# Gates of two column groups between the inverse's halves, the second LN in two parts on ScalarE, and the way up by column groups

## The diff under test

- TensorE's order: the front transposes of sample `n` go ahead of the last tile of the way down, and gates 0 and 1 go between the inverse's halves. Gates 2, 3 and 4 follow the output, then come the back transposes, gate 5, and the way up in groups 0 to 1, 2 to 3 and 4 to 7, with the transposes of `v` and the first half of the spectrum between them.
- The way up takes a column group for both row halves at once, 708 columns in two banks, with two such pairs of banks. SiLU, the high part and the low part handle 708 columns at a time, and the buffer `full` has two of them; it shares memory with `h1t`.
- The second LN works in two parts, tiles 0 to 3 and 4 to 5. Its reciprocal root comes in three parts from GpSimd, and the tiles are scaled on ScalarE instead of VectorE.
- Both parts of `vt` come from VectorE, where the high part came from ScalarE.
- GpSimd adds the output bias only behind the product; the way down's first tile waits for the low parts one by one.
- Banks are numbered anew; plain renumbering is left out below.

```diff
+        full = full_all[:, 0:4 * CH].rearrange("p (b c t) -> p b c t", b=2, c=2)
+        h1t = full_all[:, 3 * CH:3 * CH + 2 * NPATCH].rearrange("p (k t) -> p k t", k=2)
...
             def up(c, lo, hi):
-                for u in range(lo, hi):
-                    ch, m = u // 8, u % 8
-                    pe.wait_ge(s.zt_done, 3 * c + (3 if u >= 2 else 2))
-                    if u == 3 and c:
+                for m in range(lo, hi):
+                    if m == 0:
+
+                        pe.wait_ge(s.zt_done, 3 * c + 3)
+                    if m == 1 and c:
 
                         pe.wait_ge(s.out_rows_done, 3 * (c - 1) + 3)
-                    if u >= 4:
-                        pe.wait_ge(s.f1_done, 16 * c + u - 3)
-                    for k in range(2):
-                        for wp, xq in PARTS:
-                            o = mm(bk[:, up_bank(u), 0:CH], fc1[:, wp, k, m * 128:(m + 1) * 128],
-                                   zt[:, xq, k, ch * CH:(ch + 1) * CH],
-                                   start=(k == 0 and (wp, xq) == PARTS[0]), stop=(k == 1 and (wp, xq) == PARTS[-1]))
+                    if m >= 2:
+                        pe.wait_ge(s.f1_done, 8 * c + m - 1)
+                    for ch in range(2):
+                        for k in range(2):
+                            for wp, xq in PARTS:
+                                o = mm(bk[:, up_banks(m), 0:CH][:, ch, :], fc1[:, wp, k, m * 128:(m + 1) * 128],
+                                       zt[:, xq, k, ch * CH:(ch + 1) * CH],
+                                       start=(k == 0 and (wp, xq) == PARTS[0]),
+                                       stop=(k == 1 and (wp, xq) == PARTS[-1]))
                     o.then_inc(s.f1_ready, 1)
...
             def down(c, t):
                 j = t // 2
                 if t == 4:
                     pe.wait_ge(s.fc2_split, 2)
-                    pe.wait_ge(s.at_lo, 16 * c + 16)
 
                     if c + 1 < B:
                         pe.wait_ge(s.vf_done, 6 * (c + 1) + 4)
                 for k in range(8):
-                    u = 8 * (t // 3) + k
-                    at = (at_high(u), at_low(u))
+                    if t == 4:
+                        pe.wait_ge(s.at_lo, 8 * c + k + 1)
+                    at = (at_high(k), at_low(k))
                     for ap, wq in PARTS:
                         o = mm(bk[0:T, DOWN_BANK[j], (t % 2) * D:(t % 2 + 1) * D],
-                               at[ap][:, (t % 3) * T:(t % 3 + 1) * T], fc2[:, wq, k, :],
+                               at[ap][:, t // 3, (t % 3) * T:(t % 3 + 1) * T], fc2[:, wq, k, :],
                                start=(k == 0 and (ap, wq) == PARTS[0]), stop=(k == 7 and (ap, wq) == PARTS[-1]))
                 if t in (5, 2, 1):
                     o.then_inc(s.f2_ready, 1)
...
-                    for t in (5, 3, 2, 0, 1):
+                    for t in (5, 3, 2, 0):
                         down(c, t)
+                if n < B:
+                    turn_front(n)
+                if i:
+                    down(c, 1)
+
                 inverse(i, 0)
-
+                if n < B:
+                    gates(n, 0)
+                    gates(n, 1)
                 inverse(i, 1)
-                if n < B:
-                    turn_front(n)
                 output(i)
                 if n < B:
-                    for g in range(4):
+                    for g in (2, 3, 4):
                         gates(n, g)
+                turn_back(i)
+                if n < B:
+                    gates(n, 5)
                 if i == 0:
                     pe.wait_ge(s.fc1_fold, 3)
                     pe.wait_ge(s.fc1_split, 2)
-                turn_back(i)
-                if n < B:
-                    gates(n, 4)
                 up(i, 0, 2)
                 if n < B:
-                    gates(n, 5)
-                up(i, 2, 8)
-                if n < B:
                     turn_v(n)
-                up(i, 8, 16)
+                up(i, 2, 4)
                 if n < B:
                     spectrum_v(n, 0)
+                up(i, 4, 8)
+                if n < B:
                     spectrum_v(n, 1)
...
+            def apply2(c, lo, hi):
+                act.wait_ge(s.nb2_done, 2 * c + 1 + (lo > 0))
+
+                if c + 1 < B:
+                    act.wait_ge(s.xt_ready, 3 * (c + 1) + 3)
+                for t in range(lo, hi):
+                    A(ln[:, t, :], hb[c % 2][:, t, :], ACT.Identity, scale=rs2[:, 1, t:t + 1], bias=nb2[:, t:t + 1]
+                      ).then_inc(s.ln2_done, 1)
+
...
-                    A(full[:, u % 3, :], bank, ACT.Silu, bias=fb1[:, u % 8:u % 8 + 1])
-                    A(at_high(u), bank, ACT.Silu, bias=fb1[:, u % 8:u % 8 + 1]).then_inc(s.f1_done, 1)
...
+                    A(full[:, m % 2, :, :], bank, ACT.Silu, bias=fb1[:, m:m + 1])
+                    A(at_high(m), bank, ACT.Silu, bias=fb1[:, m:m + 1]).then_inc(s.f1_done, 1)
...
-                    for g in range(4):
+                    for g in range(3):
                         last_tap(n, g)
+                apply2(i, 0, 4)
+                if n < B:
+                    last_tap(n, 3)
+                apply2(i, 4, NT)
+                if n < B:
+                    last_tap(n, 4)
...
                 zt_high(i)
                 if n < B:
-                    last_tap(n, 4)
+                    last_tap(n, 5)
                 silu(i, 0, 2)
-                if n < B:
-                    last_tap(n, 5)
-                silu(i, 2, 8)
-                residue(i)
-                if n < B:
-                    vt_high(n)
-                silu(i, 8, 16)
-                if n < B:
-                    spectrum_v(n)
+                residue(i, 0, 2)
+                silu(i, 2, 4)
+                residue(i, 2, NT)
+                if n < B:
+                    spectrum_v(n, 0)
+                silu(i, 4, 8)
+                if n < B:
+                    spectrum_v(n, 1)
...
-                gate_y(i)
                 if n < B:
                     xt_low(n)
-                residual(i)
-                norm2(i)
-                if n < B:
                     taps(n, 0)
                     taps(n, 1)
-                apply2(i)
+                gate_y(i)
+                residual(i, 0)
+                residual(i, 1)
+                spread2(i, 0)
+                residual(i, 2)
+                spread2(i, 1)
+                spread2(i, 2)
+                shift2(i, 0)
                 if n < B:
                     taps(n, 2)
+                shift2(i, 1)
+                if n < B:
                     taps(n, 3)
                 zt_low(i)
                 coefficients(i)
                 if n < B:
                     taps(n, 4)
                     taps(n, 5)
-                    vt_low(n)
+                    vt_split(n)
...
             def add_out_bias(i):
 
                 pool.wait_ge(s.ln1_done, 6 * i + 6)
+                pool.wait_ge(s.pw_done, 28 * (i + 1))
                 g.tensor_tensor(hb[i % 2], hb[i % 2], bc(bout, 1, NT), ALU.add).then_inc(s.h_bias_done, 1)
...
             def low_part(c, lo, hi):
-                for u in range(lo, hi):
-                    pool.wait_ge(s.f1_done, 16 * c + u + 1)
-                    g.tensor_tensor(at_low(u), full[:, u % 3, :], at_high(u).bitcast(F32), ALU.subtract
+                for m in range(lo, hi):
+                    pool.wait_ge(s.f1_done, 8 * c + m + 1)
+                    g.tensor_tensor(at_low(m), full[:, m % 2, :, :], at_high(m).bitcast(F32), ALU.subtract
                                     ).then_inc(s.at_lo, 1)
...
-                root2(i)
+                add_out_bias(i)
                 if n < B:
                     v_times_x1(n, 0)
+                for part in range(3):
+                    root2(i, part)
+                if n < B:
                     v_times_x1(n, 1)
-                low_part(i, 0, 8)
+                low_part(i, 0, 4)
                 add_down_bias(i)
-                low_part(i, 8, 16)
+                low_part(i, 4, 8)
```

More of the change, by code:

```diff
@@ L56, with up_banks @@
 PAIR_AT = {2: 1, 1: 2, 0: 3}
-DOWN_BANK = {2: 5, 1: 6, 0: 7}
-def up_bank(u):
-    return (0, 1, 2, 7)[u % 4]
+DOWN_BANK = {2: 4, 1: 5, 0: 7}
+ROW_BANK = (0, 1, 6)
+KRAW_BANK = (4, 5, 7, 4, 5, 7)
+def up_banks(m):
+    return slice(0, 2) if m % 2 == 0 else slice(6, 8)
 def bc(ap, axis, n):
@@ L161, in __init__ @@
         self.rs2_done = sem("rs2_done")
+        self.nb2_done = sem("nb2_done")
         self.ln2_done = sem("ln2_done")
@@ L209, in program @@
         ln = sb("ln", [T, NT, D])
-        with nc.sbuf_tensor("at0", [128, 2, 8, CH], F32R) as at0:
+        with nc.sbuf_tensor("at0", [128, 2, 4, 2, CH], F32R) as at0:
             pass
@@ L219, in program @@
         xt = sb("xt", [128, 2, 2, L + 2], F32R)
-        with nc.sbuf_tensor("at1_hi", [128, 8, CH], F32R) as at1_hi:
+        with nc.sbuf_tensor("at1_hi", [128, 4, 2, CH], F32R) as at1_hi:
             pass
@@ L237, in program @@
```

(157 more changed lines are left out.)

21 lines of the change are left out of this document (9 added, 12 removed).

## The computation

```python
h = concat([silu(patches @ W1 + b1) @ W2 + b2, concat([emb[ids], stft_feat @ proj.T + b])], axis=1)
x = layernorm(h)                                        # first LN
x0, x1, v = split(short_conv(x @ W_in + b_in), 3)       # the gates: 6 groups of 128 columns, 3 taps
v = causal_fft_conv(v * x1, filter) + filter_bias       # spectrum, product, inverse
h = h + (v * x0) @ W_out + b_out
z = layernorm(h)                                        # second LN
z = layernorm_affine(z)                                 # the FFN's own LN
h_out = z_residual + 0.5 * (silu(z @ fc1 + fb1) @ fc2 + fb2)   # way up to 1024 columns, way down
```

## Where the time went without the edit

| What | Value |
|---|---|
| Median of 3 runs | 796.69 us (795.99 to 799.03) |
| Profiled execution: time, and its span | 800.17 us, 798.4 us |
| PE busy, share of the span | 713.2 us, 89% |
| DVE busy | 542.6 us, 68% |
| ACT busy | 312.4 us, 39% |
| POOL busy | 243.7 us, 31% |
| PE at the way up (L532) waiting for `at_hi` of ACT | 13.2 us |
| PE at the gates (L464) waiting for `uc` of DVE | 17.5 us |
| PE at the last way down (L549) waiting for `at_lo` of POOL | 3.4 us |
| Mean granted TensorE clock | 0.955 |

### Its profile

How to read it: one execution, slowest core, us unless ns; L and a number is a source line. 1 busy time by engine, 2 the same in 40 slices (tenths; PEclk the granted TensorE clock), 3 DMA queues, 4 the chain that set the end, 5 groups by cost and what they waited for, 6 DMA issues and landing times.

```text
span 798.4 us, 11087 instructions
## 1 busy us (share of the span) xinstructions
PE 713.2 (89%) x4400; PEld 661.8 (83%) x4400; DVE 542.6 (68%) x914; ACT 312.4 (39%) x584; POOL 243.7 (31%) x185
## 2 busy tenths in 40 slices
PE   7868883989998999899998999999989998999668
PEld 5757773888997899789988898889988997998668
DVE  7884679764968397946784696739683879458401
ACT  1304331267124922284127612581249213840270
POOL 0302121545013702262224402360137022630270
PEclk9977986899999999999999999999999999999799
DMA  8700003000110011001000010001100010000001
GB/s 217 237 9 1 0 13 130 1 1 1 41 34 2 1 38 37 0 1 38 24 13 1 3 49 24 1 1 38 36 1 1 1 33 5 0 2 27 11 1 37
DMA packets 10077, 22.19 MB, mean 28 GB/s; under 512 B 855, under 2 KB 6851, under 8 KB 9386
## 3 DMA queue, kind: packets, MB, share of 16 engines
q1 hardware_dynamic: 9660, 20.22, 8.3%
q10 hardware_dynamic: 366, 1.27, 0.6%
HBM read 15.66 MB, written 5.80 MB: 27 GB/s over the span
## 4 chain that ended last, share of the span: by engine, by line
PE 63%; DVE 22%; ACT 5%; POOL 5%; issue 3%; DMA 1%; POOLq 0%; SPq 0%; ACTq 0%
PE banks L549 15%; PE banks L532 9%; PE banks L497 9%; PE banks L400 8%; PE banks L464 7%; PE banks L511 5%; DVE uc L1025 3%; DVE uc L1022 3%; DVE ln L989 3%; POOL res L1211 3%; PE banks L414 3%; POOL at_lo L1220 2%; ACT res L778 2%; PE banks L438 2%; PE banks L430 2%
## 5 line engine op out<-in xcount | busy, mean ns | idle before, releaser
L532 PE MATMUL banks<-zt,fc 128*128 128x354 f32 x768 | 134.3, 330 | 16.6 <-ACT at_hi L772 13.2
L532 PEld LDWEIGHTS banks<-zt,fc 128*128 128x128 f32 x768 | 125.9, 191 | 22.1 <-issue 17.4
L464 PE MATMUL banks<-xt,win 128*128 128x356 f32 x576 | 111.7, 351 | 18.9 <-DVE uc L1025 17.5
L464 PEld LDWEIGHTS banks<-xt,win 128*128 128x128 f32 x576 | 102.7, 204 | 24.5 <-DVE uc L1025 22.3
L734 ACT ACTIVATE uc<-banks,gbias,small 128x708 f32<-128x708 f32 x48 | 45.2, 941 | 122.2 <-PE banks L464 122.2
L400 PE MATMUL banks<-vt,dft 118*118 118x512 f32 (+1 forms) x432 | 82.4, 352 | 3.7 <-DVE vt L856 3.7
L400 PEld LDWEIGHTS banks<-vt,dft 118*118 118x118 f32 x432 | 68.9, 189 | 16.4 <-DVE vt L856 3.8
L771 ACT ACTIVATE full<-banks,small 128x354 f32<-128x354 f32 x128 | 72.5, 566 | 13.5 <-PE banks L532 10.5
L549 PE MATMUL banks<-fc,at_hi 128*118 128x256 f32 x384 | 71.1, 287 | 3.4 <-POOL at_lo L1220 3.4
L1220 POOL TENSOR_TENSOR at<-full,at 128x354 fp32r<-128x354 f32 x64 | 57.3, 900 | 40.0 <-ACT at L772 39.4
L549 PE MATMUL banks<-fc,at 128*118 128x256 f32 x576 | 69.2, 280 | 0.0
(11 more groups left out here) (156 smaller groups left out, 1292.2 us busy)
## 6 DMA issues: line engine op xcount, KB each, us to landing
out<-res SPq DMA_DIRECT2D x21, 236.0 KB
xp<-in_x SPq DMA_DIRECT2D x8, 588.0 KB, 4.6
setup<-in_fc_q SPq DMA_DIRECT2D x2, 1024.0 KB, 6.3
setup<-in_fc_scales SPq DMA_DIRECT2D x2, 1024.0 KB, 8.5
proj<-in_proj SPq DMA_DIRECT2D x2, 635.2 KB, 15.7
ids<-in_ids SPq DMA_DIRECT2D x8, 128.0 KB, 4.3
w<-in_w SPq DMA_DIRECT2D x1, 768.0 KB, 12.3
vf<-in_win SPq DMA_DIRECT2D x1, 768.0 KB, 18.5
```

Source lines behind the costliest of these rows:

```text
L464: o = mm(bk[:, gate_banks(g) + c, 0:CH + 2], win[:, wp, k, m * 128:(m + 1) * 128], xt[:, xq, k, c * CH:c * CH + CH + 2], start=(k == 0 and ...
L532: o = mm(bk[:, up_bank(u), 0:CH], fc1[:, wp, k, m * 128:(m + 1) * 128], zt[:, xq, k, ch * CH:(ch + 1) * CH], start=(k == 0 and (wp, xq) == ...
```

## Expected

TensorE was taken to set the pace. Per sample 4.7 us won against 7.0 lost: 2.3 slower in six samples, 14 us; first sample 2 more, last way down about 5 back: 797 + 11 = 808 us, between 785 and 824.

## Measured

Run time went up by 1.9%.

The changed kernel took 812.8 us (median of 4 runs, 810.8 to 813.59) against 797.01 us for the kernel before: a ratio of 1.019, 95% interval 1.0174 to 1.0206. The forecast was 808 us, slower.

The account below looks back on a forecast made before the run.

Parts of the forecast that it names:

- a loss of 2.3 us a turn in six turns: Whole kernel: 7.0 us lost against 4.7 won makes each of six samples about 2.3 us slower, 14 us.
- Won between the gates and the end of the way up: TensorE, gates to end of way up: some 7 us of small waits a sample, 2.3 remain, 4.7 won.
- Lost at the front transposes: TensorE ahead of the moved front transposes: 7.0 us a sample lost waiting for the first LN's tiles.
- half by the place: Front transposes ahead of the way down's last tile: TensorE arrives at 25.4 us, last tiles at 29.6, about 3.5 waiting.
- the hold-up of the products: VectorE's first two products: GpSimd's last two low parts, about 1.75 us each, run beside them and cost another 3.5 us.
- The prediction's rival, products and low parts side by side without blocking: VectorE and GpSimd overlap without blocking: each sample gains 1.2 us, about 787 us in all; no chance of its own.
- the step on the ends: Start and end of the run: first sample costs 2 us more, last way down returns about 5.

## Review

### Why the prediction was right

**The main cause.** TensorE waits for the first LN of the next sample ahead of the front transposes, which the change put before the last tile of the way down. The LN ends a chain on VectorE that begins with two products, and in the changed kernel the last two low parts on GpSimd hold these products up by 2.8 us. The trace shows 4.9 us of idle time ahead of the transposes in each of six turns, and behind it the transposes and the tile take 2.0 us longer than with the wait gone: together nearly all of the 7.0 us that the wait costs a turn. With the front transposes and two gates put back behind the inverse, and all else of the change kept, the kernel took 771.9 us, against 812.8 us for the change and 797.5 us before.

**The direction and the sum.** The prediction set small waits won on the way from the gates to the way up against a new wait at the front transposes, which need the first LN. The forecast was 808 us, and 812.8 was measured. It took a loss of 2.3 us a turn in six turns, 14 us in all; the traces show 2.5 and 15.0. The two kinds of term behind it:

- *Won between the gates and the end of the way up: 4.7 us forecast.* Right in kind, somewhat too large. With the front transposes and the two gates back in their old place a turn took 81.5 us, 3.8 less than before. With the wait taken away in the new place (a tile later, and with two low parts cut short) it took 80.8 us, 4.5 less. A part of the excess is arithmetic: at the forecast's 0.120 us per 256 columns the 168 matmuls of that stretch (72 of 356 columns and 96 of 354) need 27.9 us and not 27.7, so 6.6 of its 37.1 us were lost, and with 2.3 us left of them 4.3 were to be won. What went away is mostly waiting: a turn of the kernel before waited 2.3 us at the gates and up to 2.5 us at the way up, and with the wait taken away in the new place 1.1 us at the gates and no more than 0.2 us at the way up. The mean granted clock of each such turn is 1.00, where it was 0.98 in four of the six turns before.
- *Lost at the front transposes: 7.0 us forecast, half by the place and half by the hold-up of the products.* TensorE reached them 25.6 us after the way up (25.4 forecast) and the last row tile came at 32.3 (29.6 forecast, and the hold-up). The sum fits: the turn without the wait, at 80.8 us, is 7.0 us shorter than that of the changed kernel, 87.8. The split did not, and that the sum came out is partly luck. The two products took 3.00 and 3.27 us in place of 1.75 each, so the hold-up is 2.8 us, not 3.5: the first product came in when a low part had already begun. The place costs the other 4.2 us. And the 7.0 us were forecast as waiting alone, where 4.9 us are idle time. What the forecast did not have is TensorE's clock. Behind the idle time it stood at 0.50 of full speed over the transposes and 0.59 over the next tile in one turn, which stretched that tile from 2.9 to 4.7 us; as a mean of the six turns the tile took 4.0 us.

**How the parts join.** With the two low parts cut short alone the kernel took 788.2 us, with the transposes one tile later alone 794.9 us, and with both 762.7 us. Each alone saves 2.7 or 2.8 us a turn and leaves about 2 us of idle time ahead of the transposes, the row tiles' pace (a pair each 1 us) and a lowered clock; both save 7.0. With the transposes and the two gates back behind the inverse the products were held up as in the changed kernel, at 3.00 and 3.27 us, and a turn took 81.5 us: in the old place the hold-up costs a turn nothing. The prediction's rival, products and low parts side by side without blocking, is ruled out by their lengths, and by the return to 1.76 and 1.78 us when the low parts were short. The time at which they meet is set by memory: the product's first buffer shares its place with the input of the way up, so the products begin just as that ends, while GpSimd still has two low parts to do.

The Trainium skill says on the page "SBUF — State Buffer", section "Who interferes with whom", that a VectorE instruction with two SBUF inputs contends with a GpSimd instruction that reads SBUF, and that the pair of ports that the two share is an exclusive lock, where the order of issue decides who blocks. The trace agrees with that: the two engines take turns, one instruction each, with 3.00, 2.97 and 3.27 us one behind another, where 1.75, 1.73 and 1.75 us are the lengths alone.

**What was wrong.** The step on the ends failed: the first sample was to cost 2 us more and the last way down to return 5. The first turn got 1.3 us shorter, the beginning up to the first product 3.1 us shorter (no run isolates why), and the end 1.3 us longer. These come to 3.1 us less, and the forecast had 3 less: that is luck, for neither of the two terms came true. From the end of the last way up to the end of the run the time fell from 25.6 to 23.1 us, 2.5 of the 5 us forecast, but the last inverse lost twice that, with 16.3 us in place of 11.2: TensorE waited 3.60 us between the halves in place of 1.35, again for a product chain that had been held up, and the second half took 7.89 us in place of 5.05, at a granted clock of 0.63. The timeline of the changed kernel:

```profile
738.06 4.95 PE L505 MATMUL banks<-idft,px 118*128 118x236 f32 x24
...
746.61 7.89 PE L505 MATMUL banks<-idft,xv 118*128 118x236 f32 x24 [3.60 <-DVE xv L1115]
```

and of the kernel before:

```profile
733.14 5.05 PE L497 MATMUL banks<-idft,xv 118*128 118x236 f32 x24 [1.35 <-DVE xv L1083]
```

With the two low parts cut short this wait was 0.77 us and the second half 5.05 us, and the end was 86.4 us long in place of 93.25. Of these 6.9 us 5.5 stand ahead of the last way down; the other 1.4 are the last way down's own, whose waits for low parts fall from 1.98 to 0.78 us when these are short. So the hold-up costs about 5.5 us once at the end as well, beside its share in each turn.

### What to carry to other kernels

Before work is moved ahead on the engine that sets the pace, take the time at which its input is ready from the chain on the other engine, and compare it with the new place: here the LN was ready 7.8 us before the old place and 6.7 us after TensorE had reached the new one. Starting a chain on VectorE earlier can put it beside GpSimd's work, and here each instruction then waited for one of the other's. A wait on TensorE can cost more than its length: here 4.9 us of idle time cost 7.0 us a turn, since the transposes and the tile behind it took 2.0 us longer, at a clock that stood at half for a part of it. Two small waits that look independent are worth removing together. Of the runs here the one with the front transposes and two gates put back still computes all that the change computes, at 771.9 us; the fastest, at 762.7 us, leaves out most of two low parts and only shows what the hold-up costs.

### What the runs showed of the hardware that was not expected

With the front transposes one tile later than in the change, TensorE stood idle for 2.07 us and then ran the transposes in three short groups, 0.3 us of idle time between them, and a lower clock followed: the inverse's first half behind them ran at a mean of 0.78 and its start lay 5.9 us ahead of the next matmuls' (393.38 to 399.29), where it is 4.6 us at a clock of 1.00 in the changed kernel (403.28 to 407.89). In the six turns of the changed kernel the wait was the same, 4.9 us, but the tile behind it took between 3.2 and 4.7 us, and this makes all of the difference between turns of 87.0 and 88.5 us: a turn less its tile is 83.7 to 83.8 us in all six. So one and the same wait has no one price.
